# Copying the slab products one group later, and double-buffered lists of routed edges, in a two-layer graph network

**Profiler page.** One profiled execution on the slowest core, in us unless ns is written; L12 is line 12 of the kernel. 1 busy time (PEld: TensorE's weight loads), 2 busy tenths in 40 slices (PEclk: granted clock), 3 DMA queues, 4 the chain that ended last, 5 costly groups with the idle time before them and its releaser, 6 DMA issues.

```text
span 4518.8 us, 116545 instructions
## 1 busy us (share of the span) xinstructions
PE 3770.2 (83%) x32992; PEld 2767.5 (61%) x32992; DVE 3127.6 (69%) x10974; ACT 2390.3 (53%) x6898; POOL 2643.6 (59%) x2692
## 2 busy tenths in 40 slices
PE   5544578898898898867889889889889885999999
PEld 5212256666666666655666666666666664777777
DVE  4877678888888888837888888888888885311111
ACT  3443466666666666635666666666666665100000
POOL 5675566776677676756667677767767665100000
PEclk9567689999999999968999999999999996899999
DMA  4333344444444444434444444444444443666676
GB/s 129 93 97 102 89 118 141 150 139 133 148 141 139 143 149 132 142 94 122 148 148 129 144 145 135 143 149 130 143 148 137 136 149 96 223 237 240 253 277 221
DMA packets 222414, 670.06 MB, mean 148 GB/s; under 512 B 77571, under 2 KB 83986, under 8 KB 202866
## 3 DMA queue, kind: packets, MB, share of 16 engines
q1 hardware_dynamic: 123462, 451.80, 29.5%
q0 software_dynamic: 84992, 132.32, 13.5%
q10 hardware_dynamic: 13612, 82.69, 4.4%
HBM read 419.69 MB, written 246.90 MB: 148 GB/s over the span
## 4 chain that ended last, share of the span: by engine, by line
PE 51%; DMA 15%; issue 11%; DVE 9%; POOL 7%; ACT 5%; DVEq 1%; ACTq 1%; SPq 0%; POOLq 0%
PE psum L1163 13%; PE psum L1094 13%; PE psum L1215 10%; DMA slabs<-new_slab 10%; PE psum L1153 7%; PE psum L1174 6%; POOL rows L611 5%; DMA rows<-table,idx 4%; ACT lo_off L885 2%; POOL agg L681 2%; DVE scanned L1484 2%; DVE win_key L1468 2%; PE psum L1070 2%; DVE rank_hot L1645 1%; ACT win_lo L892 1%
## 5 line engine op out<-in xcount | busy, mean ns | idle before, releaser
L611 POOL DMA_INDIRECT rows<-table,idx x2512 | 2476.1, 986 | 1133.7 <-issue 738.9
L1215 PE MATMUL psum<-win_key,win_lo 128*128 128x392 bf16 x3200 | 728.9, 354 | 474.1 <-ACT win_lo L892 263.3
L1468 DVE TENSOR_SCALAR win_key<-iota_k,keyT 128x392 bf16<-128x392 f16 x3200 | 1061.6, 332 | 25.9 <-PE psum L1215 21.7
L885 ACT ACTIVATE lo_off<-iota_k,loT 128x128 f16<-128x128 f16 x3200 | 1021.2, 392 | 45.6 <-issue 45.0
L1484 DVE SCALAR_TENSOR_TENSOR scanned<-scanned,maskf,psum 128x96 f32<-128x96 f32 x3232 | 986.3, 305 | 5.2
L906 ACT CAST new_slab<-psum 128x392 bf16<-128x392 f32 x800 | 388.2, 485 | 1009.0 <-PE psum L1215 690.6
L1215 PEld LDWEIGHTS psum<-win_key,win_lo 128*128 128x128 bf16 x3200 | 287.8, 102 | 774.0 <-ACT win_lo L892 316.4
L1475 DVE TENSOR_TENSOR psum<-rows,psum 128x384 f32<-128x384 f32 x628 | 350.3, 558 | 536.0 <-PE psum L1153 247.3
L1153 PE MATMUL psum<-w_edge,attr 128*128 128x384 f32 x1620 | 670.7, 517 | 11.7 <-DMA attr<-in_attr_s_dram 10.7
L1163 PE MATMUL psum<-tparts,xs 128*128 128x288 bf16 x4410 | 649.7, 306 | 0.0
L1163 PE MATMUL psum<-tparts,hot_odd 128*128 128x288 bf16 x4508 | 600.0, 287 | 12.5 <-issue 12.5
(11 more groups left out here) (182 smaller groups left out, 1983.6 us busy)
## 6 DMA issues: line engine op xcount, KB each, us to landing
slab<-slabs SPq DMA_DIRECT2D x100, 1568.0 KB, 6.6
scanned_rows<-scanned SPq DMA_DIRECT2D x202, 768.0 KB
slabs<-new_slab ACTq DMA_DIRECT2D x50, 1568.0 KB
route<-routes SPq DMA_DIRECT2D x186, 320.0 KB
attr<-in_attr_s_dram SPq DMA_DIRECT2D x204, 256.0 KB
rows<-table,idx POOLq DMA_INDIRECT x2512, 2.5
table<-msg SPq DMA_DIRECT2D x20, 240.0 KB
out_dram<-xs ACTq DMA_DIRECT2D x9, 240.0 KB
```

Source lines behind the costliest of these rows:

```text
L611: pool.indirect_dma_start(rows[:, g, k, :], None, table, bass.IndirectOffsetOnAxis(ap=idx[:, g, k:k + 1], axis=0)).then_inc(landed(c, g)[0 ...
L885: last = nc.scalar.activation(lo_off[:, r, :], iota_k[:, 0:P], ACT.Abs, bias=loT[:, ds(at + r, 1)], scale=-1.0)
L1215: last = nc.tensor.matmul(ps_win[w % 2][:, 0:KEYS], win_lo[:, w % 2, r, :], win_key[:, w % 2, r, :], start=r == 0, stop=r == WCH - 1)
L1468: return nc.vector.tensor_scalar(win_key[:, w % 2, r, :], iota_k[:, 1:], keyT[:, ds(at, 1)], None, ALU.is_equal)
```

**Old kernel.**

| what | value |
|---|---|
| time, median of 3 runs | 4524.32 us (4523.6 to 4534.13) |
| profiled execution: its time, its span | 4520.58 us, 4518.8 us |
| busy: TensorE, VectorE, GpSimd, ScalarE | 3770.2, 3127.6, 2643.6, 2390.3 us |
| 2260 to 3000 us, inside the second convolution: TensorE, VectorE, GpSimd, ScalarE busy; granted clock | 658.39, 614.13, 517.24, 490.91 of 740 us; 0.95 |
| 1200 to 2130 us, mostly routed turns of the first: TensorE busy; granted clock | 789.79 of 930 us; 0.90 |
| ScalarE waiting for the store of `rel_rows`, whole span | 20.4 us, in 5 waits |

**Task.**

```python
# layer 0, twice, then leaky_relu
msg = x[src] @ W_msg + edge_attr @ W_edge
agg = segment_max(msg, dst)
out = agg + x @ W_root + b
# layer 1, twice, relu between
agg = segment_sum(x[src], dst) / max(deg, 1)
out = x @ W_self + agg @ W_neigh + b
# around each layer
h = relu(layernorm(x)); x = x + layer(h)
```

**Change tried.** ScalarE copies the product of a window one group later: after it has made `win_lo` of the following group, instead of before `lo_off` of that group. In routed turns the delayed slab copy stands ahead of the two `gone` copies; in group 0 it is the last window of the turn before. In the last group of every fourth turn both the delayed copy and the newest one are made, so the slab is complete for its store, and in group 0 of the next turn nothing is copied. The first copy into the slab after a store, which waits for it, thus comes in group 1.

The one-hot tile `rank_hot` for the lists gets two buffers, and `rel_rows` holds the four lists of a break; they are stored by one DMA at the beginning of the next turn instead of one DMA per list, and ScalarE waits for a store once per break instead of once per list.

```diff
--- before.py
+++ after.py
@@ -185,9 +185,9 @@
                 block_hot = sb("block_hot", [P, BLOCKS, TURNS * CPG], fp16, routing)
                 block_rel = sb("block_rel", [P, BLOCKS, TURNS * CPG], fp16, routing)
                 block_pre = sb("block_pre", [P, BLOCKS, TURNS * CPG], fp16, routing)
-                rank_hot = sb("rank_hot", [P, 4 * CPG, P], fp16, routing)
+                rank_hot = sb("rank_hot", [P, 2, 4 * CPG, P], fp16, routing)
                 slot_rows = sb("slot_rows", [TURNS, CPG * P], fp16, routing)
-                rel_rows = sb("rel_rows", [BLOCKS, 4, P], fp16, routing)
+                rel_rows = sb("rel_rows", [BLOCKS, 4 * QUADS_PER, P], fp16, routing)
             routed = ExitStack()
             with routed:
                 tparts = sb("tparts", [P, HI, PARTS * D], bf16, routed)
@@ -442,6 +442,13 @@
                 edge_turn(0, c, 0, first=True)
                 edge_turns(c, 0, CSLABS)
 
+            def store_rels(us):
+                sp.wait_ge(rels_copied, us[-1] + 1)
+                of = range(us[0] * 4, min(us[-1] * 4 + 4, TURNS))
+                skip = 1 if of[0] == 0 else 0
+                sp.dma_start(routes[of[0] + skip - 1:of[-1], 0:SLOTS].rearrange("i (s r) -> s i r", s=BLOCKS),
+                             rel_rows[:, skip:len(of), :]).then_inc(rels_stored, 16)
+
             def edge_loop_ends():
                 load_attr(0, 0, 0)
                 edge_turn(0, 0, 0, first=True)
@@ -457,15 +464,11 @@
                         sp.dma_start(routes[0:TURNS, SLOTS:ROUTE], slot_rows[:, :]).then_inc(routes_stored, 16)
                     if i == QUADS_AT:
                         load_table(0)
-                    for u in quads_at(i):
-                        sp.wait_ge(rels_copied, u + 1)
-                        of = quad_groups(u)
-                        skip = 1 if u == 0 else 0
-                        sp.dma_start(routes[of[0] + skip - 1:of[-1], 0:SLOTS].rearrange("i (s r) -> s i r", s=BLOCKS),
-                                     rel_rows[:, skip:len(of), :]).then_inc(rels_stored, 16)
+                    if quads_at(i - 1):
+                        store_rels(quads_at(i - 1))
                     if i == SPLIT_AT:
                         sp.wait_ge(routes_stored, 48)
-                        sp.wait_ge(rels_stored, 16 * QUADS)
+                        sp.wait_ge(rels_stored, 16 * len(QUAD_BREAKS))
                         first_routes(0)
                     edge_turn(i, 0, i % 2)
                 sp.wait_ge(route_known, 1)
@@ -906,6 +909,15 @@
                 nc.scalar.copy(new_slab[:, :, node:node + WIN],
                                ps_win[g % 2][:, 0:KEYS].rearrange("p (k d) -> p k d", d=WIN)).then_inc(wins_copied, 1)
 
+            def copy_last_window(i, c, g, quarter, flush=True):
+
+                if g > 0:
+                    copy_slab(i, c, g - 1, quarter)
+                elif quarter > 0:
+                    copy_slab(i - 1, c, GPI - 1, quarter - 1)
+                if flush and (quarter, g) == (3, GPI - 1):
+                    copy_slab(i, c, g, quarter)
+
             def edge_turn(i, c, quarter=None):
                 for g in range(GPI):
                     if quarter is not None:
@@ -913,7 +925,7 @@
                     stage_indices(i, c, g)
                     if quarter is not None:
                         lo_hots(i - 1, c, g)
-                        copy_slab(i, c, g, quarter)
+                        copy_last_window(i, c, g, quarter)
 
             def copy_gone(i, c, s):
 
@@ -927,9 +939,13 @@
                         stage_indices(i, c, g)
                     lo_hots(i - 1, c, g)
                     if g > 0:
+                        copy_last_window(i, c, g, quarter, False)
                         copy_gone(i + 1, c, 2 * g - 2)
                         copy_gone(i + 1, c, 2 * g - 1)
-                    copy_slab(i, c, g, quarter)
+                        if (quarter, g) == (3, GPI - 1):
+                            copy_slab(i, c, g, quarter)
+                    else:
+                        copy_last_window(i, c, g, quarter)
 
             def split_table(c, j):
 
@@ -1001,13 +1017,13 @@
                         made += 1
                         act.wait_ge(keys_copied, made)
                     for u in quads_at(i):
-                        n = len(quad_groups(u))
+                        n, at = len(quad_groups(u)), u % QUADS_PER * 4
                         act.wait_ge(rels_made, u + 1)
-                        if u > 0:
-                            act.wait_ge(rels_stored, 16 * u)
-                        nc.scalar.copy(rel_rows[:, 0:n, :], psum[0:BLOCKS, 6 + u % 2, 0:n * P].rearrange("s (i r) -> s i r", r=P)).then_inc(rels_copied, 1)
+                        if u >= QUADS_PER:
+                            act.wait_ge(rels_stored, 16 * (u // QUADS_PER))
+                        nc.scalar.copy(rel_rows[:, at:at + n, :], psum[0:BLOCKS, 6 + u % 2, 0:n * P].rearrange("s (i r) -> s i r", r=P)).then_inc(rels_copied, 1)
                     if i == SPLIT_AT:
-                        act.wait_ge(rels_stored, 16 * QUADS)
+                        act.wait_ge(rels_stored, 16 * len(QUAD_BREAKS))
                         act.wait_ge(route_known, 1)
                         split_table(0, 0)
                     if i == HOTS_AT:
@@ -1298,7 +1314,7 @@
                 for n, i in enumerate(quad_groups(u)):
                     for k in range(CPG):
                         last = nc.tensor.matmul(psum[0:BLOCKS, 6 + u % 2, n * P:(n + 1) * P], block_rel[:, :, i * CPG + k],
-                                                rank_hot[:, n * CPG + k, :], start=k == 0, stop=k == CPG - 1)
+                                                rank_hot[:, u % 2, n * CPG + k, :], start=k == 0, stop=k == CPG - 1)
                 last.then_inc(rels_made, 1)
 
             def pass_on(c):
@@ -1638,11 +1654,11 @@
 
             def find_rank_hots(u):
 
-                if u >= 1:
-                    dve.wait_ge(rels_made, u)
+                if u >= 2:
+                    dve.wait_ge(rels_made, u - 1)
                 for n, i in enumerate(quad_groups(u)):
                     for k in range(CPG):
-                        last = nc.vector.tensor_scalar(rank_hot[:, n * CPG + k, :], iota_k[:, 0:P], rank_f[:, i * CPG + k:i * CPG + k + 1],
+                        last = nc.vector.tensor_scalar(rank_hot[:, u % 2, n * CPG + k, :], iota_k[:, 0:P], rank_f[:, i * CPG + k:i * CPG + k + 1],
                                                        None, ALU.is_equal)
                 last.then_inc(ranks_hot, 1)
```

**Predicted.** Edge turns were taken as four fifths of the span, with about 8.7 us per slab lost to the store, which stops all engines. Savings of 158 + 28 + 8 = 194 us from 4524 gave 4330 us, range 4240 to 4430 us.

**After the run.** The kernel now needs 5.6% less time.

The changed kernel takes 4270.38 us (median of 4 runs, 4260.03 to 4278.73) where the kernel before took 4523.96 us beside it: a ratio of 0.9438, 95% interval 0.9408 to 0.9468, or 254 us less. The prediction said 4330 us, 194 us less, in a range of 4240 to 4430 us.

The account below looks back on a forecast made before the run.

Parts of the forecast that it names:

- The stop at the slab store: Routed turns at a slab store: moving indices and `win_lo` ahead of ScalarE's wait saves 3.5 us per slab, 158 us.
- The rest of the stop: After a slab store: TensorE still stands at the third collected block for a `gone` copy, about 4 us instead of 6.2.
- A turn between stores gains little: Routed turns without a store: little gain, since GpSimd's twelve gathers at about 1.25 us already fill 15.0 us.
- The lists: Breaks: two `rank_hot` buffers remove some 28 us of VectorE's 33.4 us wait; single store, a few of ScalarE's 20.4 us.
- The turns before routing: Turns ahead of the routed ones: the change may give 8 us.
- The other side: Routed turns: TensorE, stopped less, gets clock 0.87 instead of 0.95, 250 us more, 4580 us; slower by over 0.3%: 0.03.

**Why the prediction was right, and where a step of it was wrong.**

The main cause of the 254 us is the order of ScalarE's stream. The later slab copies alone took the kernel from 4534.71 to 4306.07 us; the new lists alone took it to 4490.73 us. Within the copies two things add up: the wait for the slab store no longer stands ahead of the next group's indices and `win_lo` (130 us when only the first copy after a store was moved), and in every group ScalarE no longer waits for a window before it prepares the next one (97 us when all copies were moved and the wait for the store was kept where it was).

**The stop at the slab store was the largest item: right.** The prediction read from the trace of the kernel before that ScalarE stood 7.97 us for a store, behind which GpSimd stood 4.93 and TensorE 6.23 us, and put 2.5 to 4.2 us per store on moving the indices and `win_lo` ahead of it. It took what a slab loses to its store as 8.7 us, from three distances between stores; over all 43 it is 7.6 us (67.4 against 59.8 for four ordinary turns). With only that copy moved, on top of the new lists, the stores in the routed turns came 64.5 us apart instead of 67.6, 3.1 us less, and GpSimd's wait for indices over the span fell from 255.7 us with the lists alone to 94.7 us. With all copies moved but the wait for the store kept in its old place it stayed at 249.6 us. The Trainium skill (Perfetto Trace Analysis, Tensor Engine Instruction) says that ScalarE's execution queue is strictly first in, first out; the trace agrees: at a store of the kernel before, the `lo_off` of the next group started at 2967.70 us, after the copy that had waited (2967.32 us).

**The rest of the stop was taken too large.** It was put at about 4 us of TensorE per store, ahead of the third collected block, whose bank is freed by a `gone` copy. The place was right and the size was not: the changed kernel waits there 66.7 us in 42 waits, 1.6 us each. A second stop was not foreseen: in the turn with the store TensorE now waits about as long again for VectorE's `win_key`. The waits of TensorE over 21 distances between stores in the second convolution, 2147.7 to 3563.9 us before:

```profile
PE psum L1215 <- ACT win_lo L892: 120.3, 40, 7.0
PE psum L1215 <- DVE win_key L1468: 21.5, 36, 1.0
```

and 1994.3 to 3323.2 us after:

```profile
PE psum L1231 <- DVE win_key L1484: 62.4, 86, 2.7
PE psum L1179 <- ACT gone L933: 28.9, 19, 2.8
```

**A cost of the stop that was not in the sum: TensorE's clock.** Granted clock around one store (TensorE's busy time in us and its instructions, the same of weight loads, VectorE, ScalarE and GpSimd, then the clock, the DMA share and GB/s), the kernel before:

```profile
2960.00:2967.00 7.00, 3.46 (x27) 2.25 (x24) 4.09 (x14) 0.00 (x0) 3.90 (x4) 1.00 0.78 308
2967.00:2972.00 5.00, 2.31 (x9) 1.25 (x10) 4.03 (x16) 3.69 (x12) 1.75 (x2) 0.62 0.05 10
2972.00:2977.00 5.00, 5.00 (x26) 3.15 (x25) 3.12 (x13) 3.42 (x12) 3.78 (x5) 0.69 0.46 154
```

and the changed kernel:

```profile
2756.00:2760.00 4.00, 3.64 (x24) 2.12 (x22) 3.43 (x13) 0.74 (x3) 3.09 (x4) 1.00 0.86 331
2760.00:2765.00 5.00, 3.25 (x22) 2.26 (x23) 4.62 (x17) 5.00 (x16) 3.78 (x5) 1.00 0.19 42
```

In the stop of 6.2 us the clock fell to its lower level, 1.2 GHz, for some microseconds (0.62 and 0.69 are means over both levels), and a window of four matmuls took 1.49 us instead of 0.83. After the short stop of the changed kernel it stayed at 1.00. Over the 25 us behind each of 43 routed stores the mean clock was under 0.99 every time before, and 16 times after. From 2260 to 3000 us it went from 0.95 to 0.99. The Trainium skill (TensorE: Matmul & The Clock Gate, HAM oscillation) describes this: a matmul kernel that waits for data between its tiles starts the next tile at the half rate; here the trace of the kernel before shows it once per slab.

How much the clock gave back can be estimated from the 21 distances above, which hold 12,181 matmuls in both kernels; before:

```profile
2147.67:3563.88 1416.21, 1264.36 (x12181) 921.42 (x12180) 1180.83 (x4201) 943.16 (x2772) 993.66 (x1008) 0.96 0.47 141
```

and after:

```profile
1994.28:3323.19 1328.91, 1237.17 (x12181) 913.75 (x12180) 1171.13 (x4200) 933.30 (x2772) 995.82 (x1010) 0.98 0.49 150
```

They took 87.3 us less, and TensorE's busy time in them fell by 27.2 us. By TensorE's account about three tenths of the gain there are faster matmuls, and the rest is less waiting. No run changed the clock by itself.

**"A turn between stores gains little, because GpSimd's twelve gathers already fill 15.0 us": a term put at nothing that measured about 32 us.** The turns from one store to the next, each from its first window to the first window of the next turn (us, mean over 41 of the 43 distances, as the last of each convolution has no turn behind it; ordinary turns are those without the store):

| kernel | turn with the store | second | third | fourth |
|---|---|---|---|---|
| before | 21.99 | 14.95 | 15.00 | 15.46 |
| lists alone | 22.29 | 14.93 | 15.04 | 15.29 |
| lists, all copies later, store's wait kept in its old place | 21.03 | 14.41 | 14.35 | 16.27 |
| lists, only the first copy after a store later | 19.03 | 14.93 | 15.04 | 15.44 |
| the whole change | 18.19 | 14.30 | 14.36 | 16.01 |

Two ordinary turns fell by 0.65 us, below the 15.0 us that were called filled, and the fourth gave 0.55 us back: 0.74 us per slab, 32 us over 43. The windows of one such turn in the timeline before (start, duration, engine, line, operation, count, idle before and releaser):

```profile
2983.34 0.83 PE L1215 MATMUL psum<-win_key,win_lo 128*128 128x392 bf16 x4
2986.61 0.83 PE L1215 MATMUL psum<-win_key,win_lo 128*128 128x392 bf16 x4
2989.85 0.84 PE L1215 MATMUL psum<-win_key,win_lo 128*128 128x392 bf16 x4 [0.45 <-ACT win_lo L892]
2993.25 0.83 PE L1215 MATMUL psum<-win_key,win_lo 128*128 128x392 bf16 x4
2998.26 0.83 PE L1215 MATMUL psum<-win_key,win_lo 128*128 128x392 bf16 x4
```

and after, with VectorE's adds:

```profile
2599.18 0.83 PE L1231 MATMUL psum<-win_key,win_lo 128*128 128x392 bf16 x4
...
2602.45 0.83 PE L1231 MATMUL psum<-win_key,win_lo 128*128 128x392 bf16 x4
...
2605.07 0.83 PE L1231 MATMUL psum<-win_key,win_lo 128*128 128x392 bf16 x4
...
2608.46 0.83 PE L1231 MATMUL psum<-win_key,win_lo 128*128 128x392 bf16 x4
...
2613.21 0.56 DVE L1491 TENSOR_TENSOR psum<-rows,psum 128x384 f32<-128x384 f32 x1 [2.39 <-DMA rows<-table,idx]
2613.47 0.83 PE L1231 MATMUL psum<-win_key,win_lo 128*128 128x392 bf16 x4
```

Three of the four gaps are the same in both (3.27, 3.4 and 5.01 us); the one from group 1 to group 2, the only one with no edge product on TensorE, shrank from 3.24 to 2.62 us. There the loop window, slab copy (0.48 us), `lo_off` (1.27), `win_lo` (0.63), next window was longer than TensorE's own work. The later copy takes it apart, and in this turn TensorE's stop of 0.45 us ahead of the third window is gone. GpSimd's pace is a bound all the same, over the whole period. It issues on through the long turn with the store, so it is ahead in the next two turns; at the end of the third, in the rows above, VectorE waits 2.39 us for gathered rows, and the fourth turn is longer than before. GpSimd's waits for others over the same 21 distances between stores, before:

```profile
POOL rows L611 <- ACT idx L897: 92.1, 48, 5.4
POOL rows L611 <- DVE psum L1475: 33.7, 23, 2.5
```

and after:

```profile
POOL rows L614 <- ACT idx L900: 29.5, 73, 2.2
POOL rows L614 <- DVE psum L1491: 16.2, 6, 3.2
```

That is 6.0 us of a distance of 67.4 us before and 2.2 us of 63.3 us after. The rest, GpSimd's own 48 gathers, is 61.4 and 61.1 us per slab, near the 60 us of the prediction, so GpSimd now stands close to being the limit. The wrong step was to hold a single turn against a bound that holds only from store to store.

**The lists: mechanism right, size right for the buffers, nothing for the store.** The prediction put 28 us on VectorE no longer waiting for `rank_hot`, and a few on the single store. Two buffers alone brought 35 us (22 to 48); one store per break alone brought none (ratio 0.9993); both together 45 us (32 to 58). The intervals overlap, so whether the single store adds to the buffers is not settled by these times; ScalarE's wait for the per-list stores, which grew from 20.4 to 32.0 us once VectorE was faster, speaks for a small part. In the changed kernel ScalarE waits 23.0 us in 5 waits for the single stores, so the few microseconds that were to come off its 20.4 us did not.

**The turns before routing: mis-sized.** They were given 8 us; with the later copies alone the sixth store was issued 30.4 us earlier (645.9 against 676.3). With both parts it came 62.9 us earlier, where the two alone give 30.4 and 39.5. The reason is the order in every group and not the place of the store's wait: with the lists alone the sixth store came at 636.8 us, with only the first copy after a store moved at 641.8, with all copies moved but the store's wait kept at 611.5, and with the whole change at 613.4. ScalarE's wait for a window's product between the second and the sixth store, in these four runs in this order:

```profile
ACT new_slab L909 <- PE psum L1218: 76.6, 64, 2.9
...
ACT new_slab L909 <- PE psum L1224: 76.6, 61, 2.7
...
ACT new_slab L909 <- PE psum L1234: 7.4, 6, 1.7
...
ACT new_slab L909 <- PE psum L1231: 6.4, 6, 1.6
```

**The other side** (TensorE, stopped less, gets a lower clock, 4580 us) did not happen: its share of busy time rose from 83 to 86%, and the mean granted clock of the profiled span from 0.902 to 0.929.

**The sum.** In the traces the turn with the store gave about 163 us (3.80 us, 43 times) where 158 were forecast, the ordinary turns 32 where nothing was, and the stretch before the sixth store 63 where 36 were (28 for the lists, 8 for the early turns). The forecast of 194 us was short by the last two. That the store's term came so near is in part luck: with its own mechanism alone, the moved first copy, the turn with the store fell by 3.3 us (22.29 to 19.03) and the kernel by 130 us. The rest of the 163 us came with the new order in every group, which the term did not have; what the faster clock gave is inside all of these figures.

**What to carry to other kernels.**

In an engine's stream, look at what stands behind a wait: if the work behind it feeds other engines and the work at it does not, swap them, above all around a long DMA that comes once per round. Here one copy, moved once in four turns behind the next group's `lo_off`, indices and `win_lo`, was worth 130 us of 4490, and all copies moved 210. A bound of one engine that equals the turn it is compared with is no proof that the engine sets it: check it over the whole period in which the engine can run ahead. Here two turns of four went below GpSimd's 15.0 us, and the four together did not.

**What was not expected of the hardware.**

A stop of 6.2 us of TensorE cost more than itself: the matmuls behind it ran at the half clock, with 16 matmuls in 4.05 us against 2.12 us at full clock, while a stop of 0.9 us left the clock at 1.00. Over the span the same 32,992 matmuls were 90 us shorter (3770.2 to 3680.5 us busy); in the run with the store's wait kept early, where TensorE stood 5.87 us at the store, they took 3722.5 us. How much of the 254 us is clock was not measured by itself; by TensorE's busy time it was about three tenths of the gain between the stores of the second convolution.
